# A Flamingo block on eight cores: the spread values cleared by two engines before x arrives, and four programs put in another order

**Trace summary.** How to read it: one execution, slowest core, us unless ns; L and a number is a source line. 1 busy time by engine, 2 the same in 40 slices (tenths; PEclk the granted TensorE clock), 3 DMA queues, 4 the chain that set the end, 5 groups by cost and what they waited for, 6 DMA issues and landing times.

```text
span 171.8 us, 3427 instructions; the slowest of 8 cores (171.1 to 171.8 us)
## 1 busy us (share of the span) xinstructions
PE 160.8 (94%) x1126; PEld 146.0 (85%) x1126; DVE 94.5 (55%) x283; ACT 96.3 (56%) x282; POOL 106.9 (62%) x139
## 2 busy tenths in 40 slices
PE   7896888898999999999999999999999999999990
PEld 7764776767899999999999999999988788888990
DVE  2237757785574479475364982656257634412353
ACT  2249888699982487886348885434523234351300
POOL 0859584059959999949970670366631149999510
PEclk9999999999999999999999999999999999999999
DMA  5898139600004200002500100001600520000003
GB/s 91 223 283 300 36 97 316 200 4 0 0 0 168 82 2 6 0 2 74 175 0 0 61 4 2 0 4 32 216 0 22 211 78 0 0 0 4 0 0 122
DMA packets 6124, 12.09 MB, mean 70 GB/s; under 512 B 725, under 2 KB 3932, under 8 KB 5596
## 3 DMA queue, kind: packets, MB, share of 16 engines
...
## 4 chain that ended last, share of the span: by engine, by line
PE 81%; DVE 5%; ACT 4%; DMA 4%; issue 2%; SPq 1%; DVEq 0%; ACTq 0%
PE ps_gu L489 17%; PE ps_c L420 11%; PE ps_s L532 8%; PE ps_gu L532 8%; PE ps_d L511 8%; PE ps_c L439 4%; PE ps_a L359 4%; PE ps_s L388 4%; DMA wq<-in_wq 4%; PE ps_b L407 2%; ACT pr L647 2%; PE ps_c L553 2%; PE ps_a L553 2%; PE ps_d L549 1%; PE ps_c L407 1%
## 5 line engine op out<-in xcount | busy, mean ns | idle before, releaser
L647 ACT ACTIVATE pr<-ps_s,mx 128x77 f32<-128x77 f32 x128 | 30.9, 342 | 7.9 <-DVE mx L810 7.7
L1038 POOL TENSOR_TENSOR kbd<-kt,consts 128x616 fp32r<-128x616 f32 x16 | 19.3, 1222 | 4.7 <-DVE kt L794 2.9
L420 PE MATMUL ps_c<-vbd,pT 128*128 128x136 f32 (+1 forms) x160 | 20.3, 280 | 1.2 <-DVE pT L820 1.2
L1060 POOL TENSOR_TENSOR h<-vn_room,h 128x256 fp32r<-128x256 f32 x20 | 14.6, 736 | 10.6 <-ACT h L700 10.6
L420 PEld LDWEIGHTS ps_c<-vbd,pT 128*128 128x128 f32 (+1 forms) x160 | 19.1, 188 | 2.0 <-DVE pT L820 1.7
L489 PE MATMUL ps_gu<-x2T,wg 128*128 128x256 f32 x120 | 18.7, 291 | 0.3 <-issue 0.3
L1073 POOL TENSOR_TENSOR vbd<-pT,vbd 128x256 fp32r<-128x256 f32 x18 | 13.1, 755 | 9.0 <-ACT vbd L715 9.0
L388 PE MATMUL ps_s<-kbd,qs 128*128 128x308 f32 x64 | 15.9, 335 | 2.5 <-POOL kbd L1038 1.5
L810 DVE TENSOR_REDUCE mx<-ps_s 128x4 f32<-128x308 f32 x32 | 14.8, 473 | 6.0 <-PE ps_s L388 5.8
L511 PE MATMUL ps_d<-wd,h 128*128 128x256 f32 x120 | 18.1, 289 | 0.0
L489 PE MATMUL ps_gu<-x2T,wu 128*128 128x256 f32 x120 | 17.6, 282 | 0.0
...
## 6 DMA issues: line engine op xcount, KB each, us to landing
...
```

The source lines that it names most:

```text
L420: last = mm(ps_c[:, m * VW:(m + 1) * VW], pT[0:rows, t, at], vbd[0:rows, i, :, m, b], start=(i == 0), stop=(i == NB - 1))
L647: last = nc.scalar.activation(pr[:, t, m, at:at + LK], ps_s[:, s % 2, j * LK:(j + 1) * LK], ACT.Exp, bias=mx[:, s, j:j + 1])
L1038: G.tensor_tensor(kbd[:, :, g].rearrange("p n (j k) -> p n j k", j=HG), kt[:, b, :, g].unsqueeze(2).broadcast_to([P, 2, HG, LK]), key_mask ...
L1060: G.tensor_tensor(h2[:, n_ch % HBUF, 1], hf[:, n_ch % HBUF], f32(h2[:, n_ch % HBUF, 0]), ALU.subtract).then_inc(f_hlo, 1)
```

**Old kernel.**

| | before |
|---|---|
| median of 3 runs, us | 173.77 (173.54 to 191.44) |
| the profiled execution's own time, us | 173.72 |
| its span on the slowest core, us | 171.8 (cores: 171.1 to 171.8) |
| granted TensorE clock of the cores | 0.995 to 1.000 |
| busy: PE / DVE / ACT / POOL, us | 160.8 / 94.5 / 96.3 / 106.9 |
| chain that ended last: PE / DVE / ACT / DMA | 81% / 5% / 4% / 4% |

**Task.**

```python
# x (32, 256, 256), ctx (32, 77, 128); 16 heads of 16; 8 experts of width 128, top 2, one shared FFN of width 256
x = x + tanh(g_xattn) * attention(layernorm(x), ctx, ctx, Wq, bq, Wk, bk, Wv, bv, Wo, bo)
h = layernorm(x)
shared = (silu(h @ shared_gate) * (h @ shared_up)) @ shared_down
probs  = softmax(h @ router); coef = probs of the two largest, 0 elsewhere
routed = sum over e of coef[e] * ((silu(h @ gate[e]) * (h @ up[e])) @ down[e])
x = x + tanh(g_ffn) * (shared + routed)
```

**Patch.**

`vbd` is cleared in two parts, blocks 0 to 2 by POOL and blocks 3 and 4 by DVE, each as the first thing of some size that its engine does; the DMAs that copy the values wait for both. DVE also sets the ones of `vn` ahead of the first statistics, and makes the second batch's statistics after `keys_lo(0)` and `bv_spread`. The lists of PE, ACT, DVE and POOL are put in a somewhat different order; the steps are the same.

```diff
+ZERO_POOL = 3
@@ sync, spread_values
-                sp.wait_ge(w_vzero, 1)
+                sp.wait_ge(w_vzero, 2)
@@ tensor
-            keep_warm(70); turn_x(0); keys(0); values(0); queries(0); values(1); keys(1); scores(0, 0); keys(2)
+            keep_warm(70); turn_x(0); keys(0); values(0); queries(0); values(1); keys(1); keys(2); scores(0, 0)
             keys(3); scores(0, 1); bias_through_wo(); scores(0, 2); turn_x(1); turn_p(0, 0, 0); scores(0, 3)
-            scores(0, 4); queries(1); scores(0, 5); turn_p(0, 0, 1); turn_p(0, 0, 2); scores(0, 6); scores(0, 7)
-            attend(0, 0); scores(1, 0); turn_p(0, 1, 0); turn_p(0, 1, 1); scores(1, 1); turn_p(0, 1, 2); attend(0, 1)
-            scores(1, 2); turn_o(0); scores(1, 3); out_proj(0); scores(1, 4); turn_p(1, 0, 0); turn_p(1, 0, 1)
+            scores(0, 4); queries(1); scores(0, 5); turn_p(0, 0, 1); scores(0, 6); turn_p(0, 0, 2); scores(0, 7)
+            attend(0, 0); turn_p(0, 1, 0); turn_p(0, 1, 1); scores(1, 0); turn_p(0, 1, 2); scores(1, 1); attend(0, 1)
+            turn_o(0); scores(1, 2); scores(1, 3); out_proj(0); scores(1, 4); turn_p(1, 0, 0); turn_p(1, 0, 1)
...
@@ scalar
-            norm(0); keys_hi(0); values_out(0); gains_tanh(); queries_hi(0, 0); queries_hi(0, 1); values_out(1)
-            keys_hi(1); queries_hi(0, 2); queries_hi(0, 3); keys_hi(2); exps(0, 0); keys_hi(3); norm(1); exps(0, 1)
-            exps(0, 2); probs_out(0, 0); exps(0, 3); bias_gained_out(); exps(0, 4); exps(0, 5); exps(0, 6)
-            queries_hi(1, 0); exps(0, 7); wr_hi(); queries_hi(1, 1); queries_hi(1, 2); probs_out(0, 1); exps(1, 0)
+            norm(0); values_out(0); keys_hi(0); queries_hi(0, 0); queries_hi(0, 1); values_out(1); keys_hi(1)
+            queries_hi(0, 2); queries_hi(0, 3); keys_hi(2); exps(0, 0); keys_hi(3); norm(1); exps(0, 1); exps(0, 2)
+            gains_tanh(); exps(0, 3); exps(0, 4); wr_hi(); probs_out(0, 0); exps(0, 5); weights_hi(0); exps(0, 6)
+            queries_hi(1, 0); exps(0, 7); queries_hi(1, 1); probs_out(0, 1); weights_hi(1); bias_gained_out()
...
@@ vector
             def norm_stats(b):
-                if b == 0:
-                    invariants()
+            def values_zero():
+                V.memset(vbd[:, ZERO_POOL:NB].rearrange("p i j m b c -> p (i j m b c)"), 0.0).then_inc(w_vzero, 1)
-            norm_stats(0); x_out(0); norm_stats(1); keys_lo(0); ones(); bv_spread(); queries_lo(0, 0)
-            queries_lo(0, 1); keys_lo(1); maxima(0, 0); keys_lo(2); queries_lo(0, 2); queries_lo(0, 3); maxima(0, 1)
-            keys_lo(3); maxima(0, 2); bias_gained(); x_out(1); maxima(0, 3); maxima(0, 4); maxima(0, 5)
+            invariants(); values_zero(); ones(); norm_stats(0); x_out(0); keys_lo(0); bv_spread(); norm_stats(1)
+            queries_lo(0, 0); queries_lo(0, 1); keys_lo(1); maxima(0, 0); keys_lo(2); queries_lo(0, 2)
+            queries_lo(0, 3); maxima(0, 1); keys_lo(3); maxima(0, 2); x_out(1); maxima(0, 3); maxima(0, 4)
+            maxima(0, 5); probs_out(0, 0, 1); probs_out(0, 0, 2); maxima(0, 6); bias_gained(); maxima(0, 7)
...
@@ gpsimd
-                G.memset(vbd[:].rearrange("p i j m b c -> p (i j m b c)"), 0.0).then_inc(w_vzero, 1)
+                G.memset(vbd[:, 0:ZERO_POOL].rearrange("p i j m b c -> p (i j m b c)"), 0.0).then_inc(w_vzero, 1)
-            inv_std1(0); values_zero(); keys_spread(0, 0); inv_std1(1); keys_spread(0, 1); keys_spread(0, 2)
-            keys_spread(0, 3); keys_spread(1, 0); keys_spread(1, 1); biased(0); keys_spread(1, 2); keys_spread(1, 3)
-            wr_lo(); weights_lo(1); inv_std2(0); weights_lo(2); inv_std1(2); weights_lo(3); hidden_lo(0, 0)
+            values_zero(); inv_std1(0); keys_spread(0, 0); inv_std1(1); keys_spread(0, 1); keys_spread(0, 2)
+            keys_spread(0, 3); keys_spread(1, 0); keys_spread(1, 1); wr_lo(); keys_spread(1, 2); weights_lo(1)
+            keys_spread(1, 3); biased(0); weights_lo(2); inv_std2(0); weights_lo(3); keys_spread(2, 0); inv_std1(2)
...
```

More of the change, by code:

```diff
@@ new lines, in _ @@
+            attend(0, 0); turn_p(0, 1, 0); turn_p(0, 1, 1); scores(1, 0); turn_p(0, 1, 2); scores(1, 1); attend(0, 1)
+            turn_o(0); scores(1, 2); scores(1, 3); out_proj(0); scores(1, 4); turn_p(1, 0, 0); turn_p(1, 0, 1)
+            scores(1, 5); turn_p(1, 0, 2); attend(1, 0); turn_x2(0); turn_p(1, 1, 0); scores(1, 6); scores(1, 7)
+            gate_up(0, 0); route(0); gate_up(0, 1); gate_up(0, 2); turn_p(1, 1, 1); turn_p(1, 1, 2); turn_coefs(0)
+            gate_up(0, 3); turn_x(2); attend(1, 1); queries(2); down(0, 0); gate_up(0, 4); scores(2, 0); turn_o(1)
@@ new lines, in _ @@
+            gate_up(0, 5); scores(2, 1); out_proj(1); gate_up(0, 6); scores(2, 2); down(0, 1); turn_p(2, 0, 0)
+            scores(2, 3); gate_up(0, 7); down(0, 2); down(0, 3); down(0, 4); scores(2, 4); turn_p(2, 0, 1); turn_x2(1)
+            turn_p(2, 0, 2); gate_up(0, 8); scores(2, 5); route(1); attend(2, 0); gate_up(0, 9); scores(2, 6)
+            scores(2, 7); turn_p(2, 1, 0); turn_coefs(1); down(0, 5); gate_up(1, 0); turn_x(3); down(0, 6)
+            turn_p(2, 1, 1); turn_p(2, 1, 2); queries(3); gate_up(1, 1); down(0, 7); scores(3, 0); scores(3, 1)
@@ new lines, in _ @@
+            attend(2, 1); down(0, 8); down(0, 9); turn_o(2); scores(3, 2); gate_up(1, 2); scores(3, 3); out_proj(2)
+            turn_p(3, 0, 0); gate_up(1, 3); scores(3, 4); scores(3, 5); turn_p(3, 0, 1); turn_p(3, 0, 2)
+            gate_up(1, 4); scores(3, 6); attend(3, 0); scores(3, 7); gate_up(1, 5); turn_p(3, 1, 0); gate_up(1, 6)
+            turn_p(3, 1, 1); turn_p(3, 1, 2); turn_x2(2); down(1, 0); attend(3, 1); gate_up(1, 7); turn_o(3)
+            down(1, 1); route(2); out_proj(3); down(1, 2); down(1, 3); down(1, 4); turn_coefs(2); gate_up(1, 8)
@@ new lines, in _ @@
+            gate_up(1, 9); turn_x2(3); down(1, 5); down(1, 6); down(1, 7); pair_gate_up(0); route(3); pair_gate_up(1)
+            down(1, 8); turn_coefs(3); down(1, 9); pair_gate_up(2); pair_gate_up(3); pair_gate_up(4)
+            pair_down(2, 0, 0); pair_gate_up(5); pair_down(2, 0, 1); pair_gate_up(6); pair_down(3, 0, 0)
+            pair_down(3, 0, 1); pair_down(3, 1, 0); pair_down(2, 1, 0); pair_down(2, 1, 1); pair_down(3, 1, 1)
+            pair_gate_up(7); pair_down(2, 2, 0); pair_down(3, 2, 0); pair_down(3, 2, 1); pair_down(2, 2, 1)
@@ new lines, in _ @@
+            pair_gate_up(8); pair_down(3, 3, 0); pair_down(3, 3, 1); pair_down(3, 4, 0); pair_down(3, 4, 1)
+            pair_down(2, 3, 0); pair_down(2, 3, 1); pair_gate_up(9); pair_down(2, 4, 0); pair_down(2, 4, 1)
+            pair_down(2, 5, 0); pair_down(3, 5, 0); pair_down(2, 5, 1); pair_down(2, 6, 0); pair_down(2, 6, 1)
+            pair_down(2, 7, 0); pair_down(2, 7, 1); pair_down(3, 5, 1); pair_down(2, 8, 0); pair_down(3, 6, 0)
+            pair_down(2, 8, 1); pair_down(2, 9, 0); pair_down(3, 6, 1); pair_down(3, 7, 0); pair_down(2, 9, 1)
@@ L588, in _ @@
+            pair_down(3, 7, 1); pair_down(3, 8, 0); pair_down(3, 8, 1); pair_down(3, 9, 0); pair_down(3, 9, 1)
         @block.scalar
@@ L739, in _ @@
[L739 to L753, removed]
@@ new lines, in _ @@
+            queries_hi(0, 2); queries_hi(0, 3); keys_hi(2); exps(0, 0); keys_hi(3); norm(1); exps(0, 1); exps(0, 2)
+            gains_tanh(); exps(0, 3); exps(0, 4); wr_hi(); probs_out(0, 0); exps(0, 5); weights_hi(0); exps(0, 6)
+            queries_hi(1, 0); exps(0, 7); queries_hi(1, 1); probs_out(0, 1); weights_hi(1); bias_gained_out()
+            weights_hi(2); queries_hi(1, 2); exps(1, 0); queries_hi(1, 3); exps(1, 1); attended_out(0); weights_hi(3)
+            exps(1, 2); exps(1, 3); probs_out(1, 0); exps(1, 4); norm2(0); exps(1, 5); x2_hi(0); probs_out(1, 1)
@@ new lines, in _ @@
+            weights_hi(4); gate_tanh(0, 0); exps(1, 6); exps(1, 7); gate_tanh(0, 1); route_exp(0); norm(2)
+            hidden_hi(0, 0); hidden_hi(0, 1); coefs_out(0); gate_tanh(0, 2); gate_tanh(0, 3); queries_hi(2, 0)
+            queries_hi(2, 1); gate_tanh(0, 4); attended_out(1); hidden_hi(0, 2); queries_hi(2, 2); queries_hi(2, 3)
+            gate_tanh(0, 5); exps(2, 0); weights_hi(5); hidden_hi(0, 3); exps(2, 1); gate_tanh(0, 6); exps(2, 2)
+            hidden_hi(0, 4); norm2(1); gate_tanh(0, 7); exps(2, 3); probs_out(2, 0); norm(3); x2_hi(1)
@@ new lines, in _ @@
+            hidden_hi(0, 5); hidden_hi(0, 6); exps(2, 4); exps(2, 5); hidden_hi(0, 7); gate_tanh(0, 8); route_exp(1)
+            gate_tanh(0, 9); coefs_out(1); exps(2, 6); probs_out(2, 1); exps(2, 7); gate_tanh(1, 0); queries_hi(3, 0)
+            queries_hi(3, 1); hidden_hi(0, 8); gate_tanh(1, 1); hidden_hi(0, 9); exps(3, 0); queries_hi(3, 2)
+            queries_hi(3, 3); exps(3, 1); attended_out(2); gate_tanh(1, 2); exps(3, 2); exps(3, 3); probs_out(3, 0)
+            hidden_hi(1, 0); hidden_hi(1, 1); hidden_hi(1, 2); exps(3, 4); gate_tanh(1, 3); gate_tanh(1, 4)
@@ new lines, in _ @@
```

(90 more changed lines are left out.)

15 lines of the change are left out of this document (removed).

**Estimate beforehand.** The prediction took TensorE to bound the kernel. From 173.77 us it subtracted 0.35 for the start and 0.3 for idle time from 20 to 45 us, giving 173.1 us, with a range of 171.6 to 174.5.

**After the run.** The kernel now needs 0.85% less time.

| | before | after |
|---|---|---|
| median, us | 173.94 | 172.16 |
| ratio, 95% interval | | 0.9915 (0.9898 to 0.9932) |
| the profiled execution's own time, us | 173.72 | 172.21 |
| spans of the eight cores, us | 171.1 to 171.8 | 169.2 to 170.3 |
| busy: PE / DVE / ACT / POOL, us | 160.8 / 94.5 / 96.3 / 106.9 | 160.9 / 95.6 / 96.1 / 105.1 |

The kernel is faster by 0.85%, some 1.5 us. The forecast of 173.1 us had the direction and held the time in its range, but gave less than half of the gain.

A forecast was written before the change was run, and what follows sets the result against it.

The forecast's parts named there:

- The tail keeps its last products, additions and store: End of the kernel: claimed last products, additions and store stay as they are; no term in the sum.
- The clearing bounds nothing, in one part or in two: Start: POOL's 4.63 us memset ends at 10.64, before the first spread at 12.71; splitting it alone moves no end.
- The estimates of 2.78 us for POOL and 1.9 for DVE: Start: times for the split clearing at POOL's rate; DVE's part 3.2 us at the rate of its own statistics.
- DVE's new order lets the first spread of keys start 1 us sooner, and 0.35 us survive: Start: low keys ahead of second statistics start the first spread an estimated 1 us sooner; 0.35 us counted.
- The scores lose most of their 1.5 us of waiting: Start, TensorE: with the first spread sooner, scores lose most of the 1.5 us they waited on spreads.
- 0.3 us of the idle 3.12 us from 20 to 45 us: TensorE, 20 to 45 us: the new order was given 0.3 us of the 3.12 us idle there.
- The rival, two waits of 1 us at new places in the lists, for 175.1 us: Reordered in-order lists: two new TensorE waits of an estimated 1 us each, making 175.1 us; no chance of its own given.

The follow-up runs named there:

- The new start alone: Kernel before with the split clearing and the new start orders on DVE, ACT and TensorE, middle and tail as before: 170.74 us mean full-clock core against 171.06.
- an early tail: Kernel before with batch 2's last products six places earlier on TensorE, nothing else moved: 170.33 us mean full-clock core against 170.89.

**Why the prediction was right in its range and wrong in where the gain lies.**

The main cause of the measured gain is the end of the kernel. The new order of TensorE has five products of batch 3 behind the last product of batch 2 instead of three, so the four additions on DVE for batch 2, which take 2.0 us, are over before batch 3's two are due. With batch 2's last two products put back directly ahead of the last three of batch 3, and nothing else in the changed kernel touched, the mean span of a core at full clock rose from 169.61 to 170.55 us on one chip, 0.94 of the 1.29 us that the change brought there. The ratio to the kernel before went from 0.9918 to 0.9966, and the median time at full clock from 172.04 to 172.72, with 173.22 for the kernel before. The forecast took 173.77 us, subtracted 0.35 for the start and 0.3 for idle time from 20 to 45 us, and gave the end nothing.

- **"The tail keeps its last products, additions and store", worth nothing.** This is the step that failed. The additions are the same, but when they may start isn't. The stretch from the last product's end to the end of the span went from 3.97 to 2.90 us, as DVE's last addition starts 0.08 us behind the last product in place of 0.86 (the remaining 0.3 is the last store, which ends sooner). It could be read ahead: in the kernel before, DVE's last five additions follow each other with no idle time noted, which means that DVE and not TensorE set the end, and the change moves the products that release them. By the Trainium skill, Perfetto Trace Analysis, section "Tensor Engine Instruction (MATMUL, LD_WEIGHTS)", DVE is strictly first in, first out, so batch 3's additions can't pass those of batch 2; the trace agrees, as batch 3's first half was summed at 167.36 us and its addition started at 168.18, right behind batch 2's of 167.78.
- **The clearing bounds nothing, in one part or in two.** Right. Split and moved alone it gave 0.08 us, within what the cores differ by. The estimates of 2.78 us for POOL and 1.9 for DVE met rows of 2.82 and 1.87 (the second borrowed POOL's rate, so its hit is luck), and statistics started when x landed.
- **DVE's new order lets the first spread of keys start 1 us sooner, and 0.35 us survive.** With the low half of the keys written ahead of the second batch's statistics the order does work: 12.03 us on the slowest core and 10.98 on an early one, before 12.71. But little of it survives, and less than was forecast. The new start alone, put into the kernel before, made the mean core 0.32 us faster; put on top of an early tail it gave 0.12; and of the 1.29 us of the whole change, an estimated 0.05 is left for it when the end's 0.94 and the middle's 0.30 are taken off. The time is also that of the slowest core, and there the first product with the spread values starts at 24.75 us, before at 24.76. With the new order the start hangs on when x lands, between 3.4 and 4.5 us: on seven of the eight cores the later x, the later that product, from 23.60 us to 24.75. The spans of the cores were 171.1 to 171.8 us and are 169.2 to 170.3.
- **The scores lose most of their 1.5 us of waiting.** Wrong. They wait 1.5 us still, all for the second spread: TensorE comes sooner to the first scores and so waits longer for the next.
- **0.3 us of the idle 3.12 us from 20 to 45 us.** Wrong in its place. TensorE idled 3.26 us there. From the first product with the spread values to the last product of all the changed kernel is 0.30 us shorter, in every run with its whole middle (142.65 to 142.69 us against 142.91 to 142.97), but the gap that this is traced to lies at 67 us, where the forecast counted nothing. PE reads as busy for 39.86 of the 40 us from 60 to 100, and that share hid most of the gap: by the Trainium skill, Perfetto Trace Analysis, section "Tensor Engine Instruction (MATMUL, LD_WEIGHTS)", the end of a matmul is an estimate, and the trace agrees in that its rows draw only 0.14 us of this gap as idle, while the starts lie 0.38 us too far apart. Two rows of the kernel before, and its chain of waits from 66 us:

```profile
66.41 0.96 PE L511 MATMUL ps_d<-wd,h 128*128 128x256 f32 x6
67.51 0.55 PE L388 MATMUL ps_s<-kbd,qs 128*128 128x308 f32 x2
```

```profile
66.22 0.45 PE ps_b L407 x4
66.67 0.04 issue
66.71 0.19 ACT pr L647
66.89 0.02 issue
66.91 0.55 ACT pr L647 x2
67.47 0.04 issue
67.51 0.55 PE ps_s L388 x2
```

Six products ran from 66.41; they take 0.72 us where nothing holds the next group, and here the next group came 1.10 us later, held by exponentials on ACT. The new order has other products ready at that place, and its trace has no such gap. That this gap is the whole of the 0.30 us is read from the traces and wasn't tried alone.

- **The rival, two waits of 1 us at new places in the lists, for 175.1 us.** None came in the change. How near they lie shows in the kernel of before with only batch 2's last products moved (six products of batch 3 behind them): TensorE then waited for a low half on POOL, the stretch up to the last product grew by 0.35 us, and the gain of the full-clock cores fell to 0.56 us.

So the sum's 0.35 for the start met 0.05 to 0.3, its 0.3 for the middle met 0.3 at another place, which is luck, and the missing term is the 0.94 us of the end. The time fell into the range because that was 2.9 us wide, not because the gain was placed rightly.
